# New keys' values and probabilities of paged attention held in 128-row tiles, the last 96 rows zero

### Which function is being tuned?

```python
q = rope(rmsnorm(x @ Wq.T)); k = rope(rmsnorm(x @ Wk.T)); v = x @ Wv.T
kc = k_cache[block_table].reshape(bsz, L, HK, D)          # L = 512
vc = v_cache[block_table].reshape(bsz, L, HK, D)
k_all = jnp.concatenate([kc, k], axis=1)                  # 544 keys
v_all = jnp.concatenate([vc, v], axis=1)
scores = jnp.einsum('bqhd,bkhd->bhqk', q, k_all) * SCALE  # cached keys past the length masked
probs = jax.nn.softmax(scores, axis=-1)
o = jnp.einsum('bhqk,bkhd->bqhd', probs, v_all)
x = x + jnp.einsum('bse,de->bsd', o.reshape(bsz, seqlen, HQ * D), Wo)
# then three more layers: gated MLP with LoRA, LoRA, linear with LoRA
```

### What was edited?

The tile of new values (`vn`) and the transposed probabilities of the new keys (`pn`) get 128 rows instead of 32. Both are set to zero once, by four memsets of VectorE at the end of the QKV projection's block, and from then on only their first 32 rows are written, by the load and by ScalarE's copy, as before. The product of line 836 takes the whole tiles, so it runs over 128 rows, 96 of which add zero. Since the tiles now live from the QKV projection on, they are allocated with the keys' and values' buffers, and the staging buffers of that stage's value output (`v_st`) become views of `m1`.

```diff
--- before.py
+++ after.py
@@ -162,6 +162,8 @@
         "k": [sb(f"k_pages{n}", [P, NPP + 2, HK, PSIZE]) for n in range(2)],
         "q": [sb(f"q_{n}", [P, HK, P]) for n in range(2)],
         "v0": sb("v_pages0", [P, KCH, HK * D]),
+        "vn": [sb(f"v_new{n}", [P, HK * D]) for n in range(2)],
+        "pn": [sb(f"probs_new_t{n}", [P, P]) for n in range(2)],
         "tab": sb("page_table", [1, BATCH * NPP], I32),
         "iv": sb("v_rows", [P, BATCH * KCH], I32),
         "ik": sb("k_rows", [P, BATCH * KGATHER], I32),
@@ -249,7 +251,7 @@
         assert BATCH * HPT * SEQ == NPP * HK * PSIZE
         stage = [kv["k"][n][:, 0:NPP, :, :].rearrange("p a h k -> p (a h k)")
                  .rearrange("p (b h s) -> p b h s", b=BATCH, h=HPT) for n in range(2)]
-        v_st = [sb(f"v_st{n}", [P, BANK]) for n in range(2)]
+        v_st = [m1[:, n, :] for n in range(2)]
 
 
 
@@ -336,7 +338,7 @@
                 for n in range(2 * TILES):
                     tile, col = n % TILES, n // TILES * BANK
                     sp.wait_ge(v_copied, n + 1)
-                    sp.dma_start(s["v"][tile * P:tile * P + P, col:col + BANK], v_st[n % 2][:, :]).then_inc(v_out[n % 2], 16)
+                    sp.dma_start(s["v"][tile * P:tile * P + P, col:col + BANK], v_st[n % 2]).then_inc(v_out[n % 2], 16)
                     if n == 1:
                         store(PAIRS * 2 - 1, 1)
                     if n == LATE:
@@ -484,7 +486,7 @@
 
                     act.wait_ge(v_mm, j + 1)
                     wait(act, v_out[j % 2], j // 2 * 16)
-                    nc.scalar.activation(v_st[j % 2][:, :], bank(ps, V_BANKS[j % len(V_BANKS)]), ACT.Copy).then_inc(v_copied, 1)
+                    nc.scalar.activation(v_st[j % 2], bank(ps, V_BANKS[j % len(V_BANKS)]), ACT.Copy).then_inc(v_copied, 1)
                     if 0 <= j - SPLIT_AT < CH:
                         split(PAIRS, 1, j - SPLIT_AT)
 
@@ -583,6 +585,9 @@
                     nc.vector.tensor_copy(t["seqf"][:, :], ints[:, I_SEQB:I_L1])
 
                 pairs(dve, body, later)
+                for n in range(2):
+                    nc.vector.memset(kv["vn"][n][:, :], 0.0)
+                    nc.vector.memset(kv["pn"][n][:, :], 0.0)
 
             @block.gpsimd
             def _(pool):
@@ -658,7 +663,7 @@
         PROBS = 4
         kg, q = kv["k"], kv["q"]
         vg = [kv["v0"], sb("v_pages1", [P, KCH, HK * D])]
-        vn = [sb(f"v_new{n}", [SEQ, HK * D]) for n in range(2)]
+        vn, pn = kv["vn"], kv["pn"]
         mask = [sb(f"mask{n}", [P, KEYS]) for n in range(2)]
 
         RING = 4
@@ -671,7 +676,6 @@
         tot = [sb(f"total{n}", [P, 1]) for n in range(2)]
         inv = [sb(f"inv{n}", [P, 1]) for n in range(2)]
         pt = [sb(f"probs_t{n}", [P, KCH, P]) for n in range(2)]
-        pn = [sb(f"probs_new_t{n}", [SEQ, P]) for n in range(2)]
         o = [sb(f"o_t{n}", [P, HK, P]) for n in range(2)]
 
         k_in, k_gathered, v_in = kv["k_in"], kv["k_gathered"], kv["v_in"]
@@ -741,7 +745,7 @@
                                 load_page(sp, a, t, kv, b, n, j)
 
                             sp.wait_ge(pv_done, (b - 1) * HK)
-                        sp.dma_start(vn[n][:, :], s["v"][bass.ds(b * SEQ, SEQ), :]).then_inc(vn_in[n], 16)
+                        sp.dma_start(vn[n][0:SEQ, :], s["v"][bass.ds(b * SEQ, SEQ), :]).then_inc(vn_in[n], 16)
                         if not first:
                             store(it - 1, n)
                     if last:
@@ -869,7 +873,7 @@
 
                     wait(act, pv_done, u - 1)
                     nc.scalar.activation(pt[b][:, :, :].rearrange("p c x -> p (c x)"), bank(ps, 4 + b), ACT.Copy)
-                    nc.scalar.activation(pn[b][:, :], ps[0:SEQ, (6 + b) * BANK:(6 + b) * BANK + P], ACT.Copy)\
+                    nc.scalar.activation(pn[b][0:SEQ, :], ps[0:SEQ, (6 + b) * BANK:(6 + b) * BANK + P], ACT.Copy)\
                       .then_inc(pt_out, 1)
 
                 def body(it, first, last):
```

### Where does the old version spend its time?

How to read it: one execution, slowest core, us unless ns; L and a number is a source line. 1 busy time by engine, 2 the same in 40 slices (tenths; PEclk the granted TensorE clock), 3 DMA queues, 4 the chain that set the end, 5 groups by cost and what they waited for, 6 DMA issues and landing times. The chain is left out here.

```text
span 1595.6 us, 31468 instructions
## 1 busy us (share of the span) xinstructions
PE 1541.8 (97%) x9132; PEld 1324.9 (83%) x9132; DVE 1006.7 (63%) x2329; ACT 936.9 (59%) x2158; POOL 719.0 (45%) x1009
## 2 busy tenths in 40 slices
PE   5999999869999999999999999989999999999998
PEld 4878888759999999999999999977777788778887
DVE  8989999037878887788877888864332232243323
ACT  5788888347777777777777777763331232222321
POOL 7565656436766676676766677720000001100100
PEclk9999999989999999999999999999999999999999
DMA  5223324667877788777877787838230322522211
GB/s 153 80 106 132 132 105 159 223 194 221 265 252 240 244 260 262 227 252 252 268 246 235 256 261 243 268 149 355 105 132 0 127 73 91 195 92 91 95 46 53
DMA packets 191453, 284.80 MB, mean 178 GB/s; under 512 B 15649, under 2 KB 151073, under 8 KB 185378
## 3 DMA queue, kind: packets, MB, share of 16 engines
q1 hardware_dynamic: 163490, 184.15, 35.3%
q0 software_dynamic: 27904, 99.90, 18.5%
HBM read 239.95 MB, written 44.04 MB: 178 GB/s over the span
## 5 line engine op out<-in xcount | busy, mean ns | idle before, releaser
L835 PE MATMUL ps<-probs_t,v_pages 128*128 128x128 f32 x2048 | 270.6, 275 | 0.0
L835 PEld LDWEIGHTS ps<-probs_t,v_pages 128*128 128x128 f32 x2048 | 248.8, 192 | 3.2
L923 DVE TENSOR_TENSOR k_lo<-k_pages,k_hi 128x576 fp32r<-128x576 f32 x256 | 194.6, 761 | 59.6 <-ACT k_hi L863 59.4
L871 ACT ACTIVATE probs_t<-ps 128x512 f32<-128x512 f32 x256 | 152.8, 597 | 127.8 <-PE ps L823 125.9
L886 ACT ACTIVATE probs<-probs,low 128x544 f32<-128x544 f32 x256 | 192.0, 750 | 43.9 <-DVE low L930 27.6
L114 PE MATMUL ps<-k_hi,q_lo 128*128 128x272 f32 x512 | 177.2, 346 | 13.4 <-DVE k_lo L923 11.9
L930 DVE CUSTOM_DVE_ANT_0 probs<-ps,mask 128x544 f32<-128x544 f32 x256 | 182.4, 713 | 0.0
L114 PE MATMUL ps<-w_qkv_hi,x_lo 128*128 128x512 f32 x384 | 161.0, 419 | 16.0 <-POOL w_qkv_lo L592 10.2
L863 ACT ACTIVATE k_hi<-k_pages 128x576 fp32r<-128x576 f32 x256 | 171.2, 670 | 5.7 <-PEq L292 5.7
L772 POOL TENSOR_TENSOR q_lo<-q,q_hi 128x128 fp32r<-128x128 f32 x256 | 151.5, 592 | 20.5
L200 POOL DMA_INDIRECT k_pages<-in_k_pages,k_rows_now x128 | 134.7, 1052 | 55.1 <-issue 29.2
(11 more groups left out here) (133 smaller groups left out, 3307.0 us busy)
## 6 DMA issues: line engine op xcount, KB each, us to landing
k_pages<-in_k_pages SPq DMA_DIRECT2D x384, 128.0 KB
q_scratch<-k_pages SPq DMA_DIRECT2D x8, 2048.0 KB, 7.3
q<-q_scratch SPq DMA_DIRECT2D x32, 512.0 KB
o_scratch<-o_t SPq DMA_DIRECT2D x32, 512.0 KB, 3.4
o_in<-o_scratch SPq DMA_DIRECT2D x16, 1024.0 KB, 8.8
w_qkv<-in_w_qkv SPq DMA_DIRECT2D x11, 1024.0 KB, 9.1
w_gu<-in_w_gu SPq DMA_DIRECT2D x22, 512.0 KB, 3.9
k_pages<-k_scratch SPq DMA_DIRECT2D x64, 128.0 KB
```

The source lines that it names most:

```text
L835: nc.tensor.matmul(dst, vg[n][:, c, h * D:h * D + D], pt[b][:, c, :], start=(c == 0), stop=False)
L871: nc.scalar.activation(pt[b][:, :, :].rearrange("p c x -> p (c x)"), bank(ps, 4 + b), ACT.Copy)
L923: nc.vector.tensor_tensor(k_lo[j % RING][:, :, :], kg[n][:, :, h, :], k_hi[j % RING][:, :, :], ALU.subtract)\
```

### How fast was the old version?

| | |
|---|---|
| time, median of 3 runs | 1599.77 us (1598.49 to 1600.04) |
| span of the profiled execution | 1595.6 us |
| PE / PEld busy | 1541.8 us (97%) / 1324.9 us (83%) |
| DVE / ACT / POOL busy | 63% / 59% / 45% of the span |
| first and last product of the new keys (line 836) | 351.8 and 1069.6 us from the span's start |
| DMA, mean over the span | 178 GB/s |

### What was expected?

TensorE was taken to bound attention: removing 0.40 us a unit would win 102 us, capped at 86 by GpSimd, less 8 for new waits, so 78 us gained. Predicted 1522 us, range 1503 to 1550.

### Did it help?

New time over old: 0.9568, so faster.

The changed kernel takes 1527.72 us (1525.76 to 1537.15, 4 runs) against 1599.9 us before (1598.49 to 1600.41, 4 runs): a ratio of 0.9568, 95% interval 0.9543 to 0.9593. It is 72 us faster.

The account below looks back on a forecast made before the run.

Parts of the forecast that it names:

- TensorE bounds attention, with 0.40 us of pauses in a unit of 2.82: Attention: TensorE, busy 45.00 of 45 us, sets the pace; removing 0.40 us a unit wins at most 102 us.
- The pauses come from the change of rows, 128 to 32 and back: Around the 32-row product in attention: the array drains when rows in use change, 0.21 us before and 0.19 us after.
- The rival: Attention: idle time from accumulation's end or fp32r switch stays, 128-row loads and crowded GpSimd add a little; 1605 us, slower 0.03.
- Memsets and the moved staging cost nothing: Four memsets where VectorE is otherwise done, and value staging in the old product buffer: both put at zero.
- VectorE and ScalarE fit into the shorter unit: Attention: VectorE needs 2.26 us and ScalarE 2.16 us a unit, so both fit into 2.42 us.
- GpSimd, which waits for TensorE only 2.70 us in a sequence, caps the gain at 86 us of 102: Attention: GpSimd needs about 19.8 us a sequence, 2.48 a unit, so the gain is at most 32 x 2.70 = 86 us.
- New waits take another 8 us: Attention: with four engines and the loads near nine tenths, new waits take 8 us off the gain.
- The sum of 78 us: Whole kernel: forecast gain of 78 us, the 86 us cap less 8 us for new waits.
- The loads of key pages come near their window: Attention: the SyncE queue spends 13.22 us on twelve key pages and comes near its window.

### Why was the prediction right, and which term was off?

**The main cause.** TensorE pauses when the number of rows in use changes. A product over the 32 new keys stood between products over 128 rows, so each of 256 units paid about 0.2 us ahead of it and 0.2 us behind it. With zeros up to 128 rows the product has the same number of passes and no pause. Shown: with the product over 32 rows alone put back, everything else as changed, the kernel took 1597.9 us, 1.0001 of the time before, while the changed kernel takes 0.9568. With the two of them gone a unit's cadence on TensorE fell from 2.82 to 2.435 us, 0.38 us or 97 us over 256 units. Of these, 23 us were given back to waits for other engines, and 72 us reached the end.

- *TensorE bounds attention, with 0.40 us of pauses in a unit of 2.82.* Right. It was busy 45.00 of 45 us, so the pause was hidden inside that busy share: it could be seen only in how one weight load followed another. The pauses that went away were 0.21 and 0.18 us.
- *The pauses come from the change of rows, 128 to 32 and back.* Right, and now tested: with 64 rows the same two pauses stood (1600.8 us); with two 32-row products in a row the second added only its two passes (56.9 us over 256 units, 0.22 each) and no pause. The Trainium skill, page "TensorEngine Tiling (Array Packing)", section Key Properties, says that changing the tiling mode, and not just the tile, drains TensorE. The traces agree: in each of these kernels it takes 1.09 us from the first of the eight loads ahead to the load of fewer rows, and 0.41 or 0.42 from the last load of fewer rows, two passes included, to the next full one, and nothing is lost between two products of the same row count.
- *The rival: the pause belongs to the accumulation's end or to the switch to fp32r operands.* Wrong: the accumulation still ends and the scores are still fp32r in the changed kernel, and the load of line 114 follows after 0.23 us.
- *Memsets and the moved staging cost nothing.* Right, by the ratio of 1.0001 of the kernel that had them all and the 32-row product.
- *VectorE and ScalarE fit into the shorter unit.* Nearly. TensorE waited 2.4 us in all for VectorE's copy of the output. VectorE's own instructions grew a little, which the forecast didn't have: busy 590.6 us in attention instead of 571.5.
- *GpSimd, which waits for TensorE only 2.70 us in a sequence, caps the gain at 86 us of 102.* The mechanism was right. GpSimd ran out of slack: its wait for TensorE fell from 85.0 to 8.1 us, and a sequence took 19.8 or 20.2 us, where 19.8 was forecast. In the changed kernel 30 waits of TensorE at its score products, 18.6 us, each ended 0.06 to 0.08 us after a low part of q was done on GpSimd; about 17 us of them are new. Two of them, of 2.7 and 2.5 us, come some 10 us after places where GpSimd stood 1.8 us ahead of a gather of values, for a reason that the trace doesn't show. The kernel before has two such halts, of 2.0 us, and there TensorE lost only about 0.1 us each (2.89 and 2.91 us for a unit), while GpSimd still had the 85.0 us of slack.
- *New waits take another 8 us.* This was a guess, and it came out near: about 6 of the 23 us given back were not GpSimd's, namely VectorE's 2.4, one late gather of values (2.3) and smaller terms. The sum of 78 us came within 6 of the 72 measured: the pauses were worth 97 us where 102 was forecast, and the new waits 23 where 24 was.
- *The loads of key pages come near their window.* Not seen in the changed kernel's trace, where nothing waits for key pages. It showed only in the runs with GpSimd relieved, told at the end of this section.

What would free the 23 us stays open. With every second of GpSimd's subtractions left out the kernel took 1529.3 us, no less than 1527.7: in its profile the regular stalls shrank from 14.9 to 9.4 us, TensorE's waits for VectorE's copy rose from 2.4 to 7.1 us, and one late landing of key pages cost 7.3 us. With a quarter of VectorE's key subtractions left out it took 1523.0. With GpSimd relieved and its key gathers spread it took 1530.3 and waited for key pages more often. So GpSimd ends most of the waits, but with it relieved VectorE and the keys are next. Relieving GpSimd and VectorE together wasn't tried.

### What carries over to other kernels?

When a product over fewer rows stands between full ones, look at the distance between weight loads, not at the busy share: 1.10 and 0.41 us where 0.89 and 0.23 would do was worth 97 us over 256 visits. Filling up with rows that were zeroed once cost nothing here, as the number of passes stays. Where filling up isn't possible, putting the small products side by side pays the pause once: two in a row had no pause between them. After such a gain on the bounding engine, forecast what the other engines leave, and by their waits for the bounding engine rather than by their busy share: GpSimd was busy 31.18 of 45 us, less than VectorE (36.10) and ScalarE (34.54), yet most of the 23 of 97 us given back were waits for it. And where the trace names a releaser that had long been done, compare the ends of all the operands: here it was the other one.

### What did the runs show of the hardware?

- A lone product over fewer rows was dearer than one over all 128: 0.22 us of passes plus 0.4 us of pauses, against 0.22 (f32 operands, 128 columns). The Trainium skill, page "TensorE: Matmul & The Clock Gate", section "Why this matters for your kernels", says that a single product over 32 rows takes the time of one over 128. The passes agree (0.22 us for two in both). The time of the sequence does not: a unit took 2.82 us with the 32-row product and 2.44 with the 128-row one, because of the pauses around it.
- No pause stands around weight loads of only 32 columns. In the changed kernel the load of the 32-column transpose comes between full ones at the usual distance, 0.45 us after the first of four and 0.11 us ahead of the next:

```profile
858.88 0.48 PEld L824 LDWEIGHTS ps<-consts,probs 128*128 128x128 f32 x4
859.33 0.10 PEld L827 LDWEIGHTS ps<-consts,probs 128*32 128x32 f32 x1
859.44 0.97 PEld L839 LDWEIGHTS ps<-probs_t,v_pages 128*128 128x128 f32 x8
```

- One late load costs more than its wait. With every second subtraction of GpSimd left out, key pages once came 5.7 us late and TensorE stood idle 4.7 us; the two units there took 7.3 us longer than two others. In the 4.8 us behind the idle time the granted clock was 0.50, the lower of the two levels (1.2 of 2.4 GHz), and eight passes took 2.07 us where they take 1.06 at full clock. The stretches of that run (window, us, PE, PEld, DVE, ACT, POOL, granted clock, DMA share, GB/s):

```profile
430.00:437.70 7.70, 7.70 (x69) 7.58 (x68) 7.20 (x19) 6.63 (x17) 5.73 (x9) 1.00 0.55 144
...
444.90:449.70 4.80, 4.74 (x22) 4.68 (x23) 3.34 (x10) 3.36 (x9) 3.05 (x5) 0.50 1.10 352
```
